# Convolution taps gathered on TensorE instead of by small DMAs, o scales' trip through DRAM moved ahead, filler products in the lead, and new orders on four engines

**Profiler page.** The page is one execution under the profiler, slowest core; times in us unless marked ns, Lnnn a source line. Parts: engine busy times, 40 slices in busy tenths (PEclk is TensorE's granted clock), DMA queues, the critical chain, the costliest instruction groups (busy, mean ns, idle before and its releaser), DMA issues. The chain is left out here.

```text
span 133.3 us, 2536 instructions
## 1 busy us (share of the span) xinstructions
PE 111.7 (84%) x850; PEld 86.5 (65%) x850; DVE 93.8 (70%) x251; ACT 63.4 (48%) x139; POOL 46.7 (35%) x56
## 2 busy tenths in 40 slices
PE   1759999999999999100599999999999999899970
PEld 1538599999898899000579886786868554554620
DVE  0086998979999970004996799897775687678762
ACT  4638799876758654000515754536464030503320
POOL 1117000056290768000366969876483000000000
PEclk9999999999999999955559999999999999999997
DMA  3899999600000010021029004969499699993223
GB/s 107 258 333 420 401 416 413 193 4 2 6 1 2 2 7 0 0 47 31 2 95 212 13 0 140 249 143 184 162 187 269 176 212 252 195 234 140 81 108 128
DMA packets 20623, 19.40 MB, mean 146 GB/s; under 512 B 3392, under 2 KB 16256, under 8 KB 20224
## 3 DMA queue, kind: packets, MB, share of 16 engines
q1 hardware_dynamic: 19456, 17.13, 48.4%
q10 hardware_dynamic: 1152, 2.10, 4.8%
HBM read 15.02 MB, written 4.20 MB: 144 GB/s over the span
## 5 line engine op out<-in xcount | busy, mean ns | idle before, releaser
L385 POOL TENSOR_TENSOR probs<-probs,row_inv 128x512 f32<-128x512 f32 x16 | 16.7, 1049 | 16.1 <-DVE row_inv L907 16.1
L1291 PE MATMUL bank<-keys_diag,queries 64*128 64x128 f32 x128 | 10.2, 303 | 11.2 <-DVE probs L897 11.2
L1265 PE MATMUL bank<-mixed_hi,qkv_sign 128*128 128x256 f32 x72 | 17.7, 288 | 0.0
L525 ACT ACTIVATE probs<-probs 128x512 f32<-128x512 f32 x16 | 10.0, 627 | 15.2 <-DVE probs L897 15.2
L1266 PE MATMUL bank<-mixed_lo,qkv_sign 128*128 128x256 f32 x72 | 16.9, 278 | 0.0
L1291 PEld LDWEIGHTS bank<-keys_diag,queries 64*128 64x128 f32 x128 | 8.6, 204 | 12.5 <-issue 12.4
L531 ACT ACTIVATE probsT<-bank 128x512 f32<-128x512 f32 x16 | 9.6, 598 | 11.6 <-PE bank L1303 11.5
L391 POOL TENSOR_TENSOR x_all<-x_all,o_out 128x512 f32<-128x512 f32 x7 | 8.9, 1273 | 15.8 <-DVE o_out L921 15.8
L1327 PE MATMUL bank<-wo_sign,attn_hi 128*128 128x512 f32 x32 | 14.2, 443 | 0.0
L1265 PEld LDWEIGHTS bank<-mixed_hi,qkv_sign 128*128 128x128 f32 x72 | 13.5, 188 | 0.5 <-ACT queries L515 0.2
L367 POOL TENSOR_TENSOR keys_diag<-kv,keymask 128x512 f32<-128x512 f32 x8 | 8.3, 1041 | 15.6 <-DVE calm L876 15.6
(11 more groups left out here) (132 smaller groups left out, 223.8 us busy)
## 6 DMA issues: line engine op xcount, KB each, us to landing
rows_sb<-x_turned SPq DMA_DIRECT2D x24, 256.0 KB, 4.6
x_all<-in_x_rows SPq DMA_DIRECT2D x4, 512.0 KB, 8.9
x_turned<-x_all ACTq DMA_DIRECT2D x8, 256.0 KB, 3.4
out_rows<-x_all SPq DMA_DIRECT2D x8, 256.0 KB, 2.1
qkvT_sb<-in_qkvT SPq DMA_DIRECT2D x4, 384.0 KB, 6.0
rows_sb<-in_qkv_rows SPq DMA_DIRECT2D x1, 1536.0 KB, 10.3
rows_sb<-in_wo_rows SPq DMA_DIRECT2D x1, 1024.0 KB, 13.2
woT_sb<-in_woT SPq DMA_DIRECT2D x1, 1024.0 KB, 15.2
```

The costliest lines, as they stand in the source:

```text
L385: pool.tensor_tensor(probs[:, t % 2, h, :, :], probs[:, t % 2, h, :, :], row_inv[:, t % 2, h, :].unsqueeze(2).to_broadcast([P, HALF, TOKENS]),
L525: nc.scalar.activation(probs[:, t % 2, h, :, :], probs[:, t % 2, h, :, :], ACT.Exp, scale=float(DIM) ** -0.5).then_inc(exp_ready, 1)
L1265: mm(dst, w, mixed_hi[:, ph, cols(i % 2, PAIR)], start=(ph == 0 and n % 2 == 0), stop=False)
L1291: last = mm(ps_scores[h][:, s * P:(s + 1) * P], queries[rows, PER_TILE * t + s, :, :], keys_diag[rows, t % 2, s, :, :].rearrange("p g k -> ...
```

**Timings so far.**

- three runs: 133.85, 134.75, 135.06 us; median 134.75
- profiled execution: 135.08 us
- its span, first to last instruction: 133.3 us (1.8 us of the execution lie around it)
- busy TensorE, VectorE, ScalarE, GpSimd: 111.7, 93.8, 63.4, 46.7 us
- mean granted clock of TensorE over the span: 0.942
- DMA: 19.40 MB in 20,623 packets, mean 146 GB/s

**Computes.**

```python
h = cond(x, c)                        # per sample: softmax over 8 kernels mixes a 32x32 matrix, applied over tokens, plus bias
a = bitnet_linear(attention(q, k, v of h), Wo)   # 32 query heads, 8 kv heads of 16, within each sample
#   bitnet_linear(x, W): y = x @ sign(W).T;  y = y * (mean|W| per output row * scale);  y = nan_to_num(y, 0, 1e6, -1e6)
x = x + a
g = conv1d(x, w, kernel 9, pad 4, 4 groups) + context bias      # along the 512 positions
x = x + moe(g)                        # 8 experts of rank 16, top-2 gates, times 0.5
```

**Modification.**

1. **Taps.** The 48 DMAs of `load_taps` go. One DMA (192 KB) loads all taps into `conv_in`, between the o weights' rows and their transposed copy. `gather_conv` on TensorE picks the blocks with 12 products against `conv_rows`, a permuted identity that GpSimd copies from `ident`. They go to bank 0; VectorE's `keep_conv_weights` copies them to `conv_w_sb`, and `convolve(0)` waits for that.
2. **o scales.** The store to DRAM comes right behind the loads on SP, and the load back right behind it. `bound_o` moves up on VectorE: ahead of `row_tops(3, 0)` and `guard_qkv(2)`.
3. **Filler.** `keep_busy(2)`, two 128x128 products of the first layer's weights with themselves into bank 7, unused, at four places of the lead.
4. **Orders.** All four compute engines get new orders; ScalarE's begins with `sum_x(0)`, and SP stores output tile 1 ahead of `to_window(7)`. The functions themselves are otherwise the same.

```diff
+        conv_in = sb("conv_in", [P, 3, P])
+        conv_rows = sb("conv_rows", [P, P])
...
-        ps_convb, ps_scale_v, ps_bound = bank[6], bank[7], bank[5]
+        ps_convb, ps_scale_v, ps_bound, ps_conv_w = bank[6], bank[7], bank[5], bank[0]
...
             sp.dma_start(rows_sb[:, BLOCKS:, :], wo_rows).then_inc(in_wo_rows, 16)
+            sp.dma_start(conv_in[:, :, :], conv_w).then_inc(in_conv, 16)
             sp.dma_start(woT_sb[:, :, :], woT).then_inc(in_woT, 16)
             sp.dma_start(ffn_in_sb[:, :, :], ffn_in).then_inc(in_ffn, 16)
             sp.dma_start(ffn_out_sb[:, :], ffn_out).then_inc(in_ffn, 16)
 
 
-            def load_taps():
-                for shift in range(3):
-                    for ph in range(PHASES):
-                        for g in range(CONV_GROUPS):
-                            own = conv_w[ph * TOKENS + g * MEMBERS_IN:ph * TOKENS + (g + 1) * MEMBERS_IN, shift, :]
-                            sp.dma_start(conv_w_sb[TOKENS * shift + ph:TOKENS * (shift + 1):PHASES, g, :],
-                                         own.rearrange("c (q g o) -> c q g o", q=PHASES, g=CONV_GROUPS)[:, :, g, :]
-                                         ).then_inc(in_conv, 16)
-
-
-            def spread_o_scale():
+            def store_o_scale():
                 sp.wait_ge(scale_ready, 2)
                 sp.dma_start(o_scale_dram.rearrange("(a c) -> c a", c=P), scale_all[:, BLOCKS:],
                              allow_slow_non_contiguous=True).then_inc(o_scale_stored, 16)
+
+            def spread_o_scale():
                 sp.wait_ge(o_scale_stored, 16)
                 sp.dma_start(o_scale_bc[:, :], o_scale_dram.partition_broadcast(P)).then_inc(o_scale_ready, 16)
 
...
-            load_taps()
+            store_o_scale()
             spread_o_scale()
...
             to_window(5)
             store(0)
             to_window(6)
+            store(1)
             to_window(7)
-            store(1)
             store(2)
...
+            pool.tensor_copy(conv_rows[:, :].rearrange("p (g c q) -> p g c q", g=CONV_GROUPS, q=PHASES),
+                             ident.rearrange("p (q g c) -> p g c q", q=PHASES, g=CONV_GROUPS)
+                             ).then_inc(conv_rows_ready, 1)
             pool.wait_ge(masks_ready, 2)
...
             spread_keys(0)
+            spread_values(0)
             spread_keys(1)
-            spread_values(0)
-            clear_windows()
             normalise(0, 0)
+            normalise(0, 1)
             spread_keys(2)
-            normalise(0, 1)
+            spread_values(1)
             spread_keys(3)
             normalise(1, 0)
+            clear_windows()
             normalise(1, 1)
-            spread_values(1)
+            spread_keys(4)
             normalise(2, 0)
-            spread_keys(4)
+            residual(0)
             spread_values(2)
+            normalise(2, 1)
+            normalise(3, 0)
...
+            sum_x(0)
             turn_shares()
             sign_qkv(0)
+            sign_qkv(1)
             spread_mix_bias(0)
-            sign_qkv(1)
             sign_qkv(2)
+            keep_conv_bias()
+            high_part(0, 0)
             sign_qkv(3)
-            keep_conv_bias()
-            sum_x(0)
-            high_part(0, 0)
+            high_part(0, 1)
             spread_mix_bias(1)
-            high_part(0, 1)
             sum_x(1)
+            spread_mix_bias(2)
+            high_part(1, 0)
             sum_rows(0, 0)
             sum_rows(2, 1)
-            high_part(1, 0)
             sum_rows(4, 2)
-            spread_mix_bias(2)
             sum_x(2)
             high_part(1, 1)
             sum_x(3)
@@ -589,97 +588,97 @@
             scale_qkv(0, 4)
...
             sign_wo(2)
             high_part(2, 1)
+            exponents(0, 0)
             scale_qkv(1, 3)
-            exponents(0, 0)
+            exponents(0, 1)
             scale_qkv(1, 4)
             scale_qkv(1, 5)
-            sign_wo(3)
-            exponents(0, 1)
             copy_probsT(0, 0)
-            high_part(3, 0)
             scale_qkv(2, 0)
...
-            copy_probsT(1, 0)
+            exponents(2, 0)
+            exponents(2, 1)
             copy_probsT(1, 1)
-            exponents(2, 1)
+            scale_qkv(3, 0)
+            scale_qkv(3, 1)
             attn_high(1)
-            copy_probsT(2, 0)
-            scale_qkv(3, 0)
             exponents(3, 0)
             exponents(3, 1)
-            scale_qkv(3, 1)
+            store_x1(0)
             scale_qkv(3, 2)
-            store_x1(0)
+            copy_probsT(2, 0)
+            copy_probsT(2, 1)
             scale_qkv(3, 3)
-            copy_probsT(2, 1)
             exponents(4, 0)
+            attn_high(2)
+            exponents(4, 1)
             scale_qkv(3, 4)
             scale_qkv(3, 5)
-            attn_high(2)
             copy_probsT(3, 0)
-            exponents(4, 1)
+            exponents(5, 0)
             copy_probsT(3, 1)
-            exponents(5, 0)
-            exponents(5, 1)
-            attn_high(3)
...
-            store_x1(3)
             attn_high(5)
             copy_probsT(6, 0)
+            store_x1(3)
+            copy_probsT(6, 1)
             exponents(7, 0)
-            store_x1(4)
-            copy_probsT(6, 1)
             exponents(7, 1)
             copy_convT(1)
             attn_high(6)
             copy_probsT(7, 0)
+            store_x1(4)
             gate_exponent(0)
             copy_probsT(7, 1)
             store_x1(5)
             copy_gatedT(0)
             attn_high(7)
             copy_convT(2)
-            store_x1(6)
             gate_exponent(1)
             copy_gatedT(1)
+            store_x1(6)
             copy_convT(3)
+            gate_exponent(2)
             store_x1(7)
...
+            def keep_conv_weights():
+                dve.wait_ge(conv_w_done, 1)
+                v.tensor_copy(conv_w_sb[:, :, :].rearrange("p g o -> p (g o)"),
+                              ps_conv_w[0:WINDOW, 0:P]).then_inc(conv_w_ready, 1)
+
             def bias_conv(t):
                 dve.wait_ge(conv_done, t + 1)
                 if t == 0:
@@ -996,38 +1000,38 @@
             keep_shares()
...
             attn_low(0)
             row_inverses(1, 0)
+            shift_rows(2, 0)
+            low_part(3, 1)
+            row_tops(2, 1)
+            shift_rows(2, 1)
             row_inverses(1, 1)
-            row_tops(2, 1)
-            shift_rows(2, 0)
-            shift_rows(2, 1)
-            low_part(3, 1)
+            safe_o = bound_o()
+            row_tops(3, 0)
+            guard_qkv(2, safe_qkv)
             row_totals(2, 0)
-            guard_qkv(2, safe_qkv)
-            turn_values(1)
-            row_tops(3, 0)
+            row_tops(3, 1)
             row_inverses(2, 0)
-            row_tops(3, 1)
-            safe_o = bound_o()
+            scale_y(0, safe_o)
+            row_totals(2, 1)
             shift_rows(3, 0)
             shift_rows(3, 1)
-            scale_y(0, safe_o)
             attn_low(1)
-            row_totals(2, 1)
+            row_totals(3, 0)
...
             row_tops(4, 1)
-            row_totals(3, 1)
-            row_inverses(3, 0)
+            keep_conv_weights()
+            shift_rows(4, 1)
             row_inverses(3, 1)
...
 
+
+            def keep_busy(n):
+                for _ in range(n):
+                    mm(bank[7][:, 0:P], cond_sb[:, COND["W0"]], cond_sb[:, COND["W0"]], start=True, stop=True)
+
             def cond_layers():
                 logits_mix = bank[2][0:SAMPLES, 0:MIXES]
                 pe.wait_ge(in_cond, 16)
                 mm(bank[0][:, 0:SAMPLES], cond_sb[:, COND["W0"]], cond_sb[:, COND["condT"]], start=True,
                    stop=True).then_inc(cond_done, 1)
+                keep_busy(2)
                 pe.wait_ge(in_layers, 16)
                 pe.wait_ge(ones_ready, 1)
                 mm(logits_mix, ones[0:1, 0:SAMPLES], cond_sb[0:1, COND["b2"]], start=True, stop=False)
                 pe.wait_ge(cond_gelu, 1)
                 mm(bank[1][:, 0:SAMPLES], cond_sb[:, COND["W1"]], gelu0[:, :], start=True, stop=True).then_inc(cond_done, 1)
+                keep_busy(2)
                 pe.wait_ge(cond_gelu, 2)
                 mm(logits_mix, gelu1[:, :], cond_sb[:, COND["W2"]], start=False, stop=True).then_inc(cond_done, 1)
 
@@ -1279,6 +1291,17 @@
...
 
+            def gather_conv():
+                pe.wait_ge(in_conv, 16)
+                pe.wait_ge(conv_rows_ready, 1)
+                pe.wait_ge(mixed_full, 2 * PAIRS)
+                taps = conv_in[:, :, :].rearrange("p sh (q g o) -> p sh g q o", q=PHASES, g=CONV_GROUPS)
+                for shift in range(3):
+                    for g in range(CONV_GROUPS):
+                        last = mm(ps_conv_w[TOKENS * shift:TOKENS * (shift + 1), TOKENS * g:TOKENS * (g + 1)],
+                                  conv_rows[:, TOKENS * g:TOKENS * (g + 1)], taps[:, shift, g, :, :], start=True, stop=True)
```

(98 more changed lines are left out.)

80 lines of the change are left out of this document (40 added, 40 removed).

**Outcome.** The kernel now needs 6.3% less time.

| | before | after |
|---|---|---|
| median of the runs | 134.44 us (133.85 to 135.06) | 126.0 us (125.74 to 127.81) |
| ratio, 95% interval | | 0.9366 [0.9305, 0.9426] |
| profiled execution, its span | 135.08, 133.3 us | 125.74, 123.9 us |
| granted clock over the span | 0.942 | 0.994 |
| busy TensorE, VectorE, ScalarE, GpSimd | 111.7, 93.8, 63.4, 46.7 us | 114.2, 93.8, 63.2, 46.6 us |

The account below looks back on a forecast made before the run. Outside the hole TensorE was taken as the bound, VectorE close behind in the first half. -11.04 - 0.92 - 1.48 - 1.3 + 1.6 + 0.7 = -12.4 us: profiled 135.08 becomes 122.6, median 122.3 us; range 119.6 to 125.8.

Parts of the forecast that it names:

- The hole: TensorE's mid-kernel idle time while VectorE awaits the o scales' row from DRAM; claimed to go: -11.04 us.
- the clock: Half clock from 64.77 to 70.19 us, claimed to stay full without the idle time: -0.92 and -1.48 us.
- The lead: Start of the kernel up to the first projection; filler and sum_x(0) first were to gain 1.3 us, ends -1.7 and +0.4.
- My first rival: Clock rises no earlier in the lead, which gives +0.4 instead of -1.3: 124.0 us; chance 0.17.
- The gather: Twelve float32 products in TensorE's dense stretch, 24 records: +1.6 us, bounds 0.4 and 3.2.
- The late windows: Late stores of x1 on ScalarE's queue delay window loads for the last convolutions: +0.7 us, bounds nothing or 2.3.
- SP's five waits: SP's window loads waiting for the convolution two tiles before, 12.3 us in all; claimed to cover most of the late stores.
- Zeros: Everything else in the engines' orders, taken at zero, with 1.5 us of gain as the far end.
- the clock rises no earlier: Rival: in the lead the clock comes up no sooner, +0.4 in place of -1.3: 124.0 us; chance 0.17.
- the windows become the bound: Rival: VectorE or the windows bound the kernel once the hole is gone, 2.2 to 2.3 more: about 125 us; chance 0.13.

Follow-up runs that it names:

- the late-scales run: Changed kernel without filler, 48 small tap DMAs issued again ahead of the o scales' store, into a tile nobody reads: 140.62 us in one run.
- the fitted filler: Kernel before with only the gather and early scales, old orders, plus five products of ones placed where TensorE waits: 122.38 us, 0.8963 of before.
- the gather-only kernel: Kernel before with only the taps' one load, the gather and the o scales' early turn; old orders, no filler: 123.96 us, 0.8995 of before.

**Why the prediction was off, step by step.**

**The hole: right.** Forecast -11.04 and -2.40 for the clock, moved -10.95 and -2.37. The cause (16 us of SP's queue) is shown by the late-scales run, and that the row is back before the bound wants it by the bracket that is missing at 48.82. The scales' store was 1.7 us later than I said (33.55 against 31.9), the margin still 2.3 us.

**The lead: the step that failed, by 2.64 us.** I took -1.3 and it was +1.34. Two things in it were wrong. I priced a filler record at 0.24 us from mixing and a lot at 0.95; it measured 1.20, longer than each wait that I meant it to fall into, and the sum charged no part of four lots to the path (worth +1.3). And I let the clock rise in time for the mixing; the first sixteen records took 3.78 us in ten of the thirteen profiled executions, among them all four with the change's filler, and 3.58 to 3.69 in the other three, two of which have no filler. My first rival named the late clock, but priced the lead at +0.4, which is a third of +1.34. Nor did the lead give 1.3 us in any of the thirteen: the earliest project(1, 0) came at 24.69, with the fitted filler, 0.72 us before the old 25.41. The Trainium skill (TensorE: Matmul & The Clock Gate, Part 1: The HAM clock gate) says that the slow part at the start varies between runs of one kernel. The traces agree: the four records behind the mixing took 1.67 and 1.43 us in two executions of the new kernel, and 1.13 to 2.08 in the eight kernels without filler, though TensorE has the same work up to there; with the change's filler the other two took 1.70 and 2.08. The rule, which I weighed and left to a rival, was the better guide to what the filler would do for the clock.

**The gather: mechanism right, size off, -0.65 us.** Forecast 1.6, measured 0.67 for the products and 0.95 with all that the new orders moved into that stretch; in the gather-only kernel, with the old orders, the stretch from project(1, 0) to score(3) grew by 0.67. Of my bounds (0.4, 3.2) the value by moved columns was the nearer one; I took the row with four times the columns.

**The late windows: right in place, too small.** I took +0.7 with 2.3 as the bound; the tail is 1.68 longer than before; without the filler it is 2.18 longer, of which putting the two orders back takes away 2.06. The step that failed: that the wait for the buffer (SP's five waits) covers the late stores, and that store(1) costs nothing. The first holds only while the store lands before the buffer comes free; tile 6's store, behind copy_gatedT(1), landed 0.9 us after it (100.8 against 99.92). The second overlooked that tile 7's three loads queue behind it.

**Zeros.** The other orders moved +0.03 us from attend(2) to attend(7). Together: 2.64 - 0.65 + 0.98 + 0.15 for the hole, the clock and this = 3.1 us, which is 125.74 - 122.6.

The forecast and my rivals "the clock rises no earlier" (124.0) and "the windows become the bound" (about 125) were given as alternatives. Two of them came true at once; each alone would have lain inside the range. The gather's error of 0.65 us ran the other way and hid part of both.

**What to carry to other kernels.**

That an engine idles does not make filler free: compare one lot with the single wait that it goes into, at the engine's speed in that stretch, and charge what sticks out to the path. When a big wait goes, take it out alone first: here that edit gives 0.90 of the old time and the package around it 0.92, because the filler pushed the lead and the reordered queues made the last windows late. Here a window load started at the latest of its data, its buffer and its turn in SP's queue; check each late tile for all three before costing a delay at nothing. And where durations at the start vary between executions, compare two leads only where that part ran alike.

**What the hardware showed.**

- The page's clock row stands at 9 all through the lead, while products there run at about half the later speed (sixteen mixing records 3.78 us, eight 1.06): in the first 15 us the durations must be read, not the clock row.
- The 48 small DMAs took SP 37.10 us to issue before and 34.84 in the late-scales run, 0.73 to 0.77 us each, against 0.43 to 0.50 for the one load of all the taps. Loads of whole tensors took 0.40 to 0.97 in these two kernels, but for one of 2.95 in the late-scales run, the last ahead of the 48.
- A float32 record with 32 columns of weights and 32 moving costs 0.02 to 0.03 us in a dense stretch.
- TensorE's same program in the lead reached total_bound at 26.65 in one kernel and at 28.65 in another (old orders with filler); the four records behind the mixing took 1.70 us in the first and 2.08 in the second.
